# A weight strip's rounding and subtraction at other places of a batch, and a routing table computed and awaited in other portions

### What does this kernel compute?

```python
xn = layer_norm(x, gamma_in); q, k, v = xn @ Wq, xn @ Wk, xn @ Wv      # 16 heads of 64
attn = softmax(causal(q @ k.T * scale)); out = attn @ v
adj = clip(attn + eye, 0, 1); deg = sum(adj, -1); feats = v
for l in range(2):
    feats = gelu((adj @ (feats @ gnn_w[l] + gnn_b[l])) / deg + feats)
x = x + layer_norm((out + feats @ lin_w + lin_b) @ Wo, gamma_out)
normed = rmsnorm(layer_norm(x)); topk of softmax(normed @ router_w.T), 2 of 8 experts
x = layer_norm(x1) + x1 + alpha * sum_e combine_e * (silu(gate_e) * up_e) @ down_e
```

### Which lines change?

The strip's subtraction stands at the head of GpSimd's next batch rather than near the end of its own. Its rounding on ScalarE stands near the end of the batch rather than in the middle. In the last batch the first two table parts are computed before the seventh pair's adjacency (index 6), and the third and fourth each one place further ahead; the fifth stays. The row loads and TensorE's sorted steps wait for 13 table steps, which give the experts and rows of the first steps, where they waited for all 16.

```diff
-        TABLE_FIRST, TABLE_REST = 16, 38
+        TABLE_ROWS, TABLE_FIRST, TABLE_REST = 13, 16, 38
...
# SyncE, row loads
                 if j == 0:
                     p_low.wait(sp, BATCHES - 2, 0)
-                    sp.wait_ge(d_tab, TABLE_FIRST)
+                    sp.wait_ge(d_tab, TABLE_ROWS)
...
# GpSimd
             def gate_up_low(b):
-                if isinstance(b, int):
-                    pool.wait_ge(w_clear, 16 * (SLOT_ROWS // (CLEAR * P)))
                 a_top.wait(pool, b, 0)
...
             def batch(b, before, routed, after):
 
+                if routed is not None:
+                    gate_up_low(b - 1)
                 graph(b, 0)
...
                 degrees(b, 7)
-                if before is not None and after is not None:
-                    gate_up_low(b)
                 if after is not None:
                     deviation(after, 1, 7)
...
             batch(1, 0, None, 2)
+            pool.wait_ge(w_clear, 16 * (SLOT_ROWS // (CLEAR * P)))
             with pool.Fori(2, BATCHES - 1) as b:
...
# TensorE
-            pe.wait_ge(d_tab, TABLE_FIRST)
+            pe.wait_ge(d_tab, TABLE_ROWS)
             sorted_stage()
...
# ScalarE
-                if before is not None and after is not None:
-                    gate_up_top(b)
                 graph(b, 5)
...
                 if before is not None:
                     tokens_transposed(before, bank[6])
+                if before is not None and after is not None:
+                    gate_up_top(b)
                 if after is not None:
                     queries_keys(after, 1)
...
# VectorE
                 layer1_out(b, 0)
+                if after is None:
+                    table_first(0)
+                    table_first(1)
                 adjacency(b, 6)
...
                 layer2_out(b, 0)
                 if after is None:
-                    table_first(0)
+                    table_first(2)
                 difference(b, 6)
...
                 layer2_out(b, 1)
                 if after is None:
-                    table_first(1)
-                if after is None:
-                    table_first(2)
+                    table_first(3)
...
                 layer2_out(b, 2)
-                if after is None:
-                    table_first(3)
                 if before is not None:
                     norm_tokens(before, 11)
```

More of the change, by code:

```diff
@@ L1875, in table_first @@
                 if i == 4:
-                    t = Table(13)
+                    t = Table(TABLE_ROWS)
                     t.ready()
```

### Where does the old version spend its time?

How to read it: one execution, slowest core, us unless ns; L and a number is a source line. 1 busy time by engine, 2 the same in 40 slices (tenths; PEclk the granted TensorE clock), 3 DMA queues, 4 the chain that set the end, 5 groups by cost and what they waited for, 6 DMA issues and landing times.

```text
span 1136.9 us, 28263 instructions
## 1 busy us (share of the span) xinstructions
PE 1050.1 (92%) x8576; PEld 854.0 (75%) x8576; DVE 889.3 (78%) x3624; ACT 780.8 (69%) x2176; POOL 509.6 (45%) x658
## 2 busy tenths in 40 slices
PE   4899999999999999999999999999999997999993
PEld 3777777777777777777777777777787875999993
DVE  4758797988888897979797979797979685767555
ACT  3768686868686868676777676767676774655651
POOL 3425244444535353626362626172727260555444
PEclk9899999999999999999999999999999998999997
DMA  6980000000000000000000000000000011222227
GB/s 187 405 285 2 9 2 18 0 17 0 17 0 17 0 17 0 17 0 17 0 17 0 17 0 17 0 17 0 17 0 9 1 62 45 58 65 72 60 62 230
DMA packets 51814, 50.04 MB, mean 44 GB/s; under 512 B 20570, under 2 KB 43100, under 8 KB 51761
## 3 DMA queue, kind: packets, MB, share of 16 engines
q1 hardware_dynamic: 47440, 40.91, 11.8%
q0 software_dynamic: 4320, 8.47, 2.2%
HBM read 21.23 MB, written 28.58 MB: 44 GB/s over the span
## 4 chain that ended last, share of the span: by engine, by line
PE 46%; DVE 35%; issue 7%; ACT 6%; DMA 3%; SPq 2%; POOL 1%; DVEq 0%; POOLq 0%
PE bank L654 40%; DVE nmax L1447 8%; DVE eb L1462 6%; DVE t L1680 4%; DVE ea L1459 3%; DVE dT L1476 2%; PE bank L1029 2%; ACT L1179 1%; PE bank L758 1%; DVE aT L1481 1%; ACT eb L1153 1%; DMA pairs<-zout,zin 1%; PE bank L797 1%; DMA zin<-slots 1%; DVE z L1504 1%
## 5 line engine op out<-in xcount | busy, mean ns | idle before, releaser
L516 POOL TENSOR_TENSOR ea<-ea,wgt 128x256 f32<-128x256 f32 x128 | 78.2, 611 | 384.2 <-DVE wgt L1471 364.6
L1447 DVE TENSOR_REDUCE nmax<-bank 128x1 f32<-128x128 f32 (+1 forms) x512 | 149.0, 345 | 68.6 <-PE bank L654 68.6
L1153 ACT ACTIVATE ea<-bank,nmax 128x128 f32<-128x128 f32 x256 | 96.2, 376 | 59.3 <-DVE nmax L1447 36.7
L1121 ACT ACTIVATE gt<-bank 128x512 f32<-128x512 f32 (+1 forms) x256 | 111.6, 493 | 36.6 <-PE bank L774 35.8
L518 POOL TENSOR_TENSOR eb<-eb,wgt 128x512 f32<-128x512 f32 x128 | 132.8, 1038 | 0.0
L654 PE MATMUL bank<-gt,vnat 128*64 128x256 f32 (+1 forms) x1024 | 111.2, 336 | 14.5 <-ACT gvT L1121 13.7
L1462 DVE SCALAR_TENSOR_TENSOR eb<-idw,ssum,eb 128x256 f32<-128x256 f32 x256 | 124.1, 521 | 0.0
L1153 ACT ACTIVATE eb<-bank,nmax 128x256 f32<-128x256 f32 x256 | 123.5, 483 | 0.0
L654 PE MATMUL bank<-gt,g 128*64 128x256 f32 (+1 forms) x1024 | 97.0, 330 | 24.1 <-DVE z L1504 24.1
L654 PEld LDWEIGHTS bank<-gt,vnat 128*64 128x64 f32 x1024 | 68.3, 136 | 60.2 <-issue 30.7
L654 PE MATMUL bank<-qk 64*128 64x128 f32 (+1 forms) x1024 | 113.3, 341 | 0.0
(11 more groups left out here) (237 smaller groups left out, 3120.9 us busy)
## 6 DMA issues: line engine op xcount, KB each, us to landing
slots<-gu_lo SPq DMA_DIRECT2D x33, 520.0 KB, 14.8
zin<-slots SPq DMA_DIRECT2D x71, 65.0 KB, 1.9
got<-pairs SPq DMA_DIRECT2D x8, 512.0 KB, 7.2
zin<-in_guT SPq DMA_DIRECT2D x14, 216.0 KB, 2.8
raw_gu<-in_guT SPq DMA_DIRECT2D x8, 352.0 KB, 3.6
out<-x_all SPq DMA_DIRECT2D x8, 256.0 KB, 2.7
pairs<-zout,zin POOLq DMA_INDIRECT x71
dn<-in_downT SPq DMA_DIRECT2D x2, 512.0 KB, 16.2
```

The costliest lines, as they stand in the source:

```text
L516: nc.gpsimd.tensor_tensor(ea[:, s], ea[:, s], wgt[:, s, 0:2].unsqueeze(2).to_broadcast([P, 2, P]), ALU.mult)
L1121: return nc.scalar.activation(o, i, ACT.Copy, **more)
L1153: done = nc.scalar.activation(e[:, s, a, :], score_bank(n, a)[:, TILE_SCORES[t]], ACT.Exp, bias=nmax[:, s, i:i + 1], accum_out=ssum[:, s, ...
L1447: done = V.tensor_reduce(nmax[:, n % 3, i:i + 1], score_bank(n, a)[:, TILE_SCORES[t]], X, ALU.max, negate=True)
```

### What were the times without the change?

| what | before |
|---|---|
| median of 3 runs | 1139.84 us (1136.29 to 1140.93) |
| profiled execution, time / span | 1138.6 us / 1136.9 us |
| TensorE, VectorE busy | 92%, 78% of the span |
| ScalarE, GpSimd busy | 69%, 45% |
| one loop batch | about 58 us |
| mean granted clock of TensorE | 0.988 |
| last batch to sorted steps | near 955 us |

### Did it help?

Run time went down by 2.8%.

The changed kernel takes 1107.04 us (median of 4 runs, 1105.25 to 1108.67), beside 1139.39 us before in the same comparison: 32.4 us less, a ratio of 0.9718 with a 95% interval of 0.9701 to 0.9734. The profiled execution has a span of 1104.8 us instead of 1136.9 us.

What follows compares the result with a forecast made beforehand. A loop batch's end was taken as set by an engine-changing chain, through VectorE held by GpSimd around the change. 1139.8 - 14 (loop) - 5.5 (change-over) = 1120 us, 8 times in 10 between 1113 and 1130.

Steps and rivals of the forecast that it cites:

- who holds whom: Loop batch: VectorE's pair of subtract-multiplies, 3.75 us in the chain against 0.60 us, is held until GpSimd pauses.
- the rounding's leaving the middle of the batch: Loop batch, ScalarE: moving the 0.55 us rounding into idle 1.22 us brings little, because the pair waits for GpSimd anyway.
- the subtraction's own term: Loop batch: taking the strip from the end of GpSimd's run releases VectorE's pair 1.09 us earlier, 14 us over 13 batches.
- costs nothing: Head of GpSimd's next batch: the subtraction is free there, GpSimd being idle for 12.4 us and VectorE nearly idle.
- the ceiling: Loop batch: TensorE waits 1.8 us for the VectorE result after the pair, so it can take the whole 1.09 us.
- the change-over to the sorted steps: Between loop and sorted steps: earlier table parts and earlier released loads together bring about 5.5 us.
- The wait of 4.24 us for the first rows: Change to the sorted steps: TensorE's 4.24 us wait goes, as earlier table parts release the loads.
- the 1.5 us forecast: Change-over: the table part between third and fourth layer outputs, 1.5 us, leaves the path to the last transposes.
- a delay at 0.4 us: Sixth adjacency: table parts moved ahead land mostly in a 2.7 us VectorE wait, delaying ScalarE by perhaps 0.4 us.
- The way to a slower kernel: Rounding delays each batch's query copy by 0.55 us, early table parts eat the transition's gain: about 1147 us; slower 0.04.

### Why was the prediction wrong?

**The main cause of the gain.** In each of 13 loop batches VectorE was held while GpSimd worked without a gap, and TensorE waited 1.84 us for the VectorE result behind that. With the strip's subtraction out of GpSimd's run and its rounding out of the batch's middle, that wait is gone: 58.03 us per batch became 56.26 us, 22.9 us of the 32.4 us. With these two moves alone and the table untouched the kernel took 1115.2 us, beside 1137.3 us.

**Right: who holds whom.** The forecast read a pair of subtract-multiplies on VectorE, 3.78 us long, as held by GpSimd. (The 0.60 us that it set beside this belong to another pair of the same form on another tile, not to the same pair; as a price without a hold they serve.) When the pair was given a form that writes out an accumulator, it took 0.40 us each instead of 3.78 us together, with GpSimd unchanged. The hold then passed to the next instruction (2.55 us), and when that had the form too, to a product of two SBUF tensors (2.58 us), each time to the end of GpSimd's last piece. The Trainium skill, page "SBUF — State Buffer", section "SBUF: two separate sides", says that VectorE and GpSimd share a port pair as an exclusive lock. By that section `tensor_scalar` can need the pair but not its form with an accumulator, and an operation with two SBUF inputs contends with a GpSimd operation that reads SBUF. The traces agree on which forms are held: 3.78 us for the pair without an accumulator, 0.40 us each with one, and 2.58 us for the product of two SBUF tensors. By that section the one that comes second waits until the first has finished; here it waited longer: the first of the pair took 3.53 us, over the ends of four GpSimd instructions and to 0.09 us behind the end of a fifth.

**Wrong: the rounding's leaving the middle of the batch "brings little, because the pair waits for GpSimd in any case".** This is the step that failed: a term put at nothing. It brought 0.70 us per batch when only the rounding was moved, and 0.88 us (57.15 to 56.27) when the subtraction had been moved already. The reason given was wrong: the pair needn't wait for the end of GpSimd's run, and when it asks makes the difference. Asking 0.36 us into one of GpSimd's products (the degree product, 0.60 us), it was let in only at the run's end, in the kernel before and with the subtraction alone moved (2.73 us). Without the rounding in the middle of the batch it asked 0.14 us into the same product and took 2.12 us, even with the strip still at the run's end. That the rounding had delayed the work ahead of the pair fits the chain of the kernel before, which runs through it with 0.55 us.

**Near: the subtraction's own term, forecast 1.09 us per batch.** With the subtraction alone moved, the pair took 1.05 us less, and the batch 0.88 us less. The rest went to something the forecast had ruled out with "costs nothing": subtracted at once at its new place, the strip held VectorE's write of the routed tokens by 0.30 us. With the rounding moved as well, the subtraction comes later and the two moves make 1.76 us. Over 13 batches that is 13 x (1.76 - 1.09) = 8.7 us of the 12.6 us by which the forecast gain was too small.

**Right: the ceiling.** The forecast noted TensorE's wait (1.8 us, measured 1.84) as room for the gain, and then counted only the strip's 1.09 us. Nearly the whole room is what the change brought.

**Too small: the change-over to the sorted steps, forecast 5.5 us, measured 7.8 us.** The wait of 4.24 us for the first rows went as forecast, and TensorE's wait for the last routed tokens fell from 1.90 to 0.38 us, the 1.5 us forecast. Left out was the clock: after the wait TensorE ran at its lower level, granted 0.50, and the stretch to the first experts' matmul took 6.22 us; now it is granted 1.00 and takes 3.77 us, 2.45 us less. Together 8.2 us; the 0.4 us between this and 7.8 were not traced in full. The early table parts work in that direction: with the table alone changed, TensorE came to the last routed tokens 0.64 us later, counted from VectorE's pair in the last loop batch (949.37 - 875.10 = 74.27 us, 949.16 - 875.53 = 73.63 us before), where the forecast had put a delay at 0.4 us. With the table part alone the kernel took 1131.9 us beside 1138.4 us, and the experts' matmuls began 8.2 us earlier. The Trainium skill, page "TensorE: Matmul & The Clock Gate", Part 1, says that the clock is gated by how busy the engine has been of late; the granted clock here agrees, 0.50 after the wait and 1.00 without it.

**Not forecast: 1.4 us in the sorted steps** (172.9 to 171.5 us). No run isolates it; with the two strip moves alone that stretch took 171.5 us and with the table alone 169.9 us, so it varies by more than this.

**The way to a slower kernel** (the rounding delays the query copy of every batch) didn't come about: ScalarE keeps 0.77 us of idle time before that copy.

**Open:** why 0.2 us decide whether VectorE slips in at the next boundary of GpSimd's instructions or stays out for several. The traces show it in every loop batch, always alike, but not the rule. How far into an instruction VectorE asks is not the whole of it: with the pair in accumulator form, the small addition asked 0.14 us into GpSimd's product of 1.03 us (867.22 and 867.08) and was kept out over two ends, to the strip's.

### What carries over to other kernels?

A VectorE instruction that lasts many times as long as its like elsewhere in the trace may be held, though the profile calls it busy; look at what GpSimd runs beside it. Curing one instruction here only handed the hold to the next, twice. So shorten GpSimd's unbroken run or move the start of the held instruction, and take as the most that can be gained the idle time of the engine that waits behind, not the length of the piece removed. A move that seems to shorten nothing, because the work behind it waits in any case, can change when that work asks. When a wait of TensorE goes, look at the granted clock after it: here the wait of 4.24 us cost 2.45 us more behind it, and the waits of 1.84 us left the clock at 1.00.

### What did the runs show of the hardware?

- A VectorE instruction two elements wide can be held as long as a large one: 2.55 us beside 0.17 us free.
- A held instruction does not always get in at the first boundary of GpSimd's instructions. Asking 0.36 us into one, the first of the pair took 3.53 us; asking 0.14 us into the same one, 0.55 us, and the second of the pair then ended 0.08 us after a later one (799.98 and 799.90).
- GpSimd's own instructions kept their length while VectorE was held 3.78 or 2.12 us (0.60, 0.60, 1.03 and 0.60 us in the kernel before, 0.60, 0.60, 1.03 and 0.61 us after).
- TensorE's granted clock averaged 0.81 in the idle 4.2 us and was 0.50 in the 4.7 us after them; with the idle time gone it stayed at 1.00. In a loop batch of the kernel before it was 1.00 in TensorE's wait of 1.84 us (821.50 to 823.30) and after it.
